# The last chunk's layers as two passes of 128 samples in a DLRM tower kernel

### Which function is being tuned?

```python
e = jnp.stack([tbl_0[ids[:, 0]], ..., tbl_26[ids[:, 26]]], axis=1)     # 2048 x 27 x 128
dot_products = jnp.einsum('bnd,bmd->bnm', e, e)
r, c = np.tril_indices(27, k=-1)
z = dot_products[:, c, r]                                              # 2048 x 351
h = jnp.concatenate([z, dense_ctx], axis=1)                            # 2048 x 367
h = jnp.maximum(h @ W_top1 + b_top1, 0.0)                              # 2048 x 512
h = jnp.maximum(h @ W_top2 + b_top2, 0.0)                              # 2048 x 256
y = h @ W_top3                                                         # 2048 x 1
```

### What was edited?

The last chunk gets two towers, one for each half of 128 samples, each with columns and PSUM banks of its own (the lookups' two banks for the first half, the gathers' two for the second). In `last_order` the splits of the first half come behind ScalarE's loads of the second half, its layers alternate with those of chunk 6 (its layer 1, then chunk 6's layer 2, and so on), and the second half's splits and layers stand at the end. For this chunk the DRAM exchange is laid out by halves, so that a load of one half reads runs of 128 samples. SyncE stores the first half, waits for it, issues all six loads of it, and then its share of the second half's stores and loads. Layers 2 and 3, the ReLUs and the copies of y take their columns and banks from the tower in the same way, and the dense rows of the last chunk come by four small loads; these parts of the diff are left out.

```diff
                    spread(splits_of(c - 1), 0.45, 0.9))
-    first, *others = layers_of(c - 1)
-    order += grams_of(c, 1) + [("store", c, 1), first, ("load", c, None)] + others
-
-    return order + splits_of(c) + layers_of(c)
+    before = layers_of(c - 1)
+    order += grams_of(c, 1) + [("store", c, 1), before[0], ("load", c, 1)] + splits_of(c)
+
+    order += [event for pair in zip(before[1:] + [None], layers_of(c)) for event in pair[::-1] if event is not None]
+    return order + splits_of(c + 1) + layers_of(c + 1)
...
         x_dram = nc.dram_tensor("gram_dram", [2, FIRSTS, FEATURES, GROUP, LANE], fp32, kind="Internal").ap()
+        last_x = x_dram[LAST_CHUNK % 2, :, :, :, :].rearrange("m n s t -> m n (s t)").rearrange("m n (h s t) -> m n h s t", h=HALVES, s=GROUP)
...
         layer_ps = [psum(f"layer_ps{i}") for i in range(LAYER_BANKS)]
+
+        def tower(z_sb, h1_more, h2_one, columns, banks):
+            n = columns.stop - columns.start
+            l1_ps = [banks[o // TILES_PER_BANK][:, o % TILES_PER_BANK * n:(o % TILES_PER_BANK + 1) * n] for o in range(o1_tiles)]
+            h1_sb = [z_sb[:, k, columns] for k in range(K_TILES)] + [h1_more[:, k, columns] for k in range(o1_tiles - K_TILES)]
+            return Tower(z_sb, columns, h1_sb, [h2_one[:, columns], h1_sb[0]], h1_sb[K_TILES][:, 0:n // Y_TILES],
+                         l1_ps, [bank[:, 0:n] for bank in banks], banks[0])
+
+        def final_tower(h):
+            return tower(spare[:, 0:K_TILES, :], spare[:, K_TILES:o1_tiles, :], spare[:, o1_tiles, :],
+                         slice(h * P, (h + 1) * P), (extra_ps, gather_ps)[h])
+
+        usual = tower(z[:, :, :], h1_rest[:, :, :], h2_first[:, :], slice(0, CHUNK), layer_ps)
+
+        final = [final_tower(h) for h in range(HALVES)]
+
+        def tower_of(c):
+            return usual if c < LAST_CHUNK else final[c - LAST_CHUNK]
...
-        def store_sample(engine, p, h, s):
+        def store_sample(engine, p, h, s, last=False):
...
             first = tile * TILE_COLS + of_tile
-            engine.dma_start(x_dram[p, :, :, s, t_half], gram[h][first:first + FIRST_COLS - of_tile:PER_TILE, :, of_tile, :]
+            out = last_x[:, :, h, s, :] if last else x_dram[p, :, :, s, t_half]
+            engine.dma_start(out, gram[h][first:first + FIRST_COLS - of_tile:PER_TILE, :, of_tile, :]
                              ).then_inc(x_written[h], 16)
...
             tile, row, first, n, dist = PAIR_RUNS[k]
-            base = p * FIRSTS * FEATURES * CHUNK + first * CHUNK
+            base = p * FIRSTS * FEATURES * CHUNK + first * CHUNK + to.columns.start
             if dist is None:
...
                 runs, rows_in_run = [[DIAGONAL * CHUNK, n]] + ([[CHUNK, dist]] if dist > 1 else []), dist
-            src = bass.AP(x_dram.tensor, base, runs + [[1, CHUNK]])
-            engine.dma_start(to.z[row:row + n * rows_in_run, tile, :], src).then_inc(ready, 16)
+            src = bass.AP(x_dram.tensor, base, runs + [[1, to.columns.stop - to.columns.start]])
+            engine.dma_start(to.z[row:row + n * rows_in_run, tile, to.columns], src).then_inc(ready, 16)
...
             store_grams(last - 1, 0, 1)
-            load_dense(last, final, final_z_ready)
+            for h in range(HALVES):
+                load_last_dense(h)
             load_z(last - 1, 0)
...
             sp.wait_ge(z_ready, (last - 1) * Z_READS + DMA_FREE)
-            store_grams(last, 1, 0)
-            store_grams(last, 1, 1, SP_SAMPLES)
-            for h in range(HALVES):
-                sp.wait_ge(x_written[h], N_CHUNKS * X_WRITES + DMA_FREE)
+            store_grams(last, 1, 0, last=True)
+            sp.wait_ge(x_written[0], N_CHUNKS * X_WRITES + DMA_FREE)
+            for k in range(len(PAIR_RUNS)):
+                load_pairs(sp, 1, k, final[0], final_z_ready[0])
+            store_grams(last, 1, 1, SP_SAMPLES, last=True)
+            sp.wait_ge(x_written[1], N_CHUNKS * X_WRITES + DMA_FREE)
             for k in SP_RUNS:
-                load_pairs(sp, 1, k, final, final_z_ready)
+                load_pairs(sp, 1, k, final[1], final_z_ready[1])
...
             sp.wait_ge(index_ready[N_CHUNKS % 2], (N_CHUNKS // 2 + 1) * 16)
-            sp.wait_ge(y_stored, 16 * N_CHUNKS + DMA_FREE)
+            sp.wait_ge(y_stored, 16 * (N_CHUNKS + 1) + DMA_FREE)
...
-
-                pe.wait_ge(y_ready, c + 1)
-                for bank in range(LAYER_BANKS):
-                    for j in range(TILES_PER_BANK):
-                        o = bank * TILES_PER_BANK + j
-                        halves = ((w1_hi, z_hi), (w1_hi, z_lo), (w1_lo, z_hi))
-                        products = [(k, w_half, z_half) for k in range(K_TILES) for w_half, z_half in halves]
-                        for n, (k, w_half, z_half) in enumerate(products):
-                            if o == 0 and n % len(halves) == 0:
-
-                                pe.wait_ge(z_split, c * K_TILES + k + 1)
-                            last = nc.tensor.matmul(layer_ps[bank][:, j * CHUNK:(j + 1) * CHUNK],
-                                                    w_half[0:K_ROWS[k], k, o * P:(o + 1) * P],
-                                                    z_half[0:K_ROWS[k], k, :],
-                                                    start=(n == 0), stop=(n == len(products) - 1))
-                    last.then_inc(l1_full, 1)
+                if to is usual:
+                    pe.wait_ge(y_ready, c + 1)
+                elif c == LAST_CHUNK:
+                    pe.wait_ge(lookup_out, lookups_before(N_CHUNKS) + LOOKUP_FREE)
+                else:
+                    pe.wait_ge(gather_out, N_CHUNKS * N_GATHERS + GATHER_FREE)
+                for o in range(o1_tiles):
+                    halves = ((w1_hi, z_hi), (w1_hi, z_lo), (w1_lo, z_hi))
+                    products = [(k, w_half, z_half) for k in range(K_TILES) for w_half, z_half in halves]
+                    for n, (k, w_half, z_half) in enumerate(products):
+                        if o == 0 and n % len(halves) == 0:
+
+                            pe.wait_ge(z_split, c * K_TILES + k + 1)
+                        last = nc.tensor.matmul(to.l1_ps[o], w_half[0:K_ROWS[k], k, o * P:(o + 1) * P],
+                                                z_half[0:K_ROWS[k], k, to.columns],
+                                                start=(n == 0), stop=(n == len(products) - 1))
+                    if o % TILES_PER_BANK == TILES_PER_BANK - 1:
+                        last.then_inc(l1_full, 1)
...
-                    act.wait_ge(l1_full, c * LAYER_BANKS + L1_FREE)
-                nc.scalar.activation(z_hi[:, k, :], to.z[:, k, :], ACT.Copy).then_inc(z_hi_ready, 1)
+                    act.wait_ge(l1_full, min(c, LAST_CHUNK) * LAYER_BANKS + L1_FREE)
+                nc.scalar.activation(z_hi[:, k, to.columns], to.z[:, k, to.columns], ACT.Copy).then_inc(z_hi_ready, 1)
...
                 for s in ACT_SAMPLES:
-                    store_sample(act, 1, 1, s)
+                    store_sample(act, 1, 1, s, last=True)
             def load_last():
-                for h in range(HALVES):
-                    act.wait_ge(x_written[h], N_CHUNKS * X_WRITES + DMA_FREE)
+                act.wait_ge(x_written[1], N_CHUNKS * X_WRITES + DMA_FREE)
                 for k in ACT_RUNS:
-                    load_pairs(act, 1, k, final, final_z_ready)
+                    load_pairs(act, 1, k, final[1], final_z_ready[1])
```

More of the change, by code:

```diff
@@ L109 @@
 LAYERS_AT = (0.66, 0.80, 0.92)
-Tower = namedtuple("Tower", ["z", "h1", "h2", "y"])
+LAST_CHUNK = N_CHUNKS - 1
+Tower = namedtuple("Tower", ["z", "columns", "h1", "h2", "y", "l1_ps", "l2_ps", "y_ps"])
 def merged(*timed):
@@ L246, in dlrm_tower @@
         Y_TILES = 4
[L247 to L254, removed]
+        Y_STEP = P // Y_TILES
         gather_ps = [psum(f"gather_ps{i}") for i in range(GATHER_BANKS)]
@@ L286, in dlrm_tower @@
         z_ready = semaphore("z_ready")
-        final_z_ready = semaphore("final_z_ready")
+        final_z_ready = [semaphore(f"final_z_ready{h}") for h in range(HALVES)]
         z_cleared = semaphore("z_cleared")
@@ L394, in prefetch_index, with load_dense, load_last_dense @@
                 load_index(c, p)
[L396 to L400, removed]
+            def load_dense(c):
+                src = dense_t[:, bass.ds(c * CHUNK, CHUNK)]
+                sp.dma_start(z[PAIR_ROWS:K_ROWS[0], 0, :], src[0:DENSE_ROWS[0], :]).then_inc(z_ready, 16)
+                sp.dma_start(z[PAIR_ROWS:K_ROWS[1], 1, :], src[DENSE_ROWS[0]:DENSE, :]).then_inc(z_ready, 16)
+            def load_last_dense(h):
+                src = dense_t[:, LAST_CHUNK * CHUNK:N_CHUNKS * CHUNK].rearrange("k (s h t) -> k h s t", s=GROUP, h=HALVES)
+                for k, rows_of in ((0, slice(0, DENSE_ROWS[0])), (1, slice(DENSE_ROWS[0], DENSE))):
+                    to = final[h].z[PAIR_ROWS:K_ROWS[k], k, final[h].columns].rearrange("p (s t) -> p s t", s=GROUP)
```

(51 more changed lines are left out.)

### What does the profiler show before the change?

One profiled execution on the slowest core, in us unless ns is written; L12 is line 12 of the kernel. 1 busy time (PEld: TensorE's weight loads), 2 busy tenths in 40 slices (PEclk: granted clock), 3 DMA queues, 4 the chain that ended last, 5 costly groups with the idle time before them and its releaser, 6 DMA issues.

```text
span 544.9 us, 10450 instructions
## 1 busy us (share of the span) xinstructions
PE 410.5 (75%) x4214; PEld 363.5 (67%) x4214; DVE 234.9 (43%) x738; ACT 144.1 (26%) x310; POOL 260.4 (48%) x269
## 2 busy tenths in 40 slices
PE   3625987859778685898968877687878878787677
PEld 3624876758677584787858765586767767576566
DVE  5728784437433353336622643335543245432000
ACT  2332332312232122222323211232223211232432
POOL 6755556455653625435563536326365263642100
PEclk9768899769979987898969889699797887968798
DMA  7957315241613205231333216132151320522220
GB/s 201 229 150 222 89 40 145 46 115 42 144 42 91 57 23 145 53 84 41 99 85 82 67 26 151 30 76 67 26 144 45 70 72 21 145 48 38 63 58 0
DMA packets 69328, 45.97 MB, mean 84 GB/s; under 512 B 53499, under 2 KB 57843, under 8 KB 69281
## 3 DMA queue, kind: packets, MB, share of 16 engines
q1 hardware_dynamic: 59255, 27.82, 21.5%
q0 software_dynamic: 8384, 17.19, 12.6%
q10 hardware_dynamic: 1642, 0.31, 0.3%
HBM read 39.53 MB, written 5.76 MB: 83 GB/s over the span
## 4 chain that ended last, share of the span: by engine, by line
PE 62%; issue 16%; another core or an unknown queue 11%; ACT 5%; DVE 3%; DMA 2%; ACTq 1%; SPq 0%; DVEq 0%
PE lookup_ps L561 32%; PE gram_ps L590 15%; PE gather_ps L546 6%; PE layer_ps L619 4%; PE layer_ps L607 4%; DVE one_hot L838 2%; ACT z L740 1%; DMA gram_dram<-gram 1%; DMA emb<-tbl 1%; DVE table_lo L845 1%; ACT gram L333 1%; ACT emb L691 1%; ACT emb L702 1%; PE layer_ps L628 0%
## 5 line engine op out<-in xcount | busy, mean ns | idle before, releaser
L514 POOL DMA_INDIRECT rows<-tbl,index x256 | 253.9, 992 | 241.4 <-issue 131.0
L838 DVE TENSOR_SCALAR one_hot<-ids_all,row_number 125x256 fp32r<-125x256 int32 x696 | 210.4, 369 | 215.0 <-PE lookup_ps L561 120.5
L561 PE MATMUL lookup_ps<-one_hot,table_hi 125*128 125x256 f32 x680 | 204.5, 328 | 41.0 <-DVE one_hot L838 18.7
L561 PE MATMUL lookup_ps<-one_hot,table_lo 125*128 125x256 f32 x680 | 189.3, 306 | 9.5 <-issue 9.1
L561 PEld LDWEIGHTS lookup_ps<-one_hot,table_hi 125*128 125x128 f32 x680 | 145.2, 214 | 50.6 <-issue 34.6
L561 PEld LDWEIGHTS lookup_ps<-one_hot,table_lo 125*128 125x128 f32 x680 | 146.0, 215 | 16.4 <-issue 16.3
L590 PE MATMUL gram_ps<-emb 128*52 128x54 f32 x2048 | 91.2, 236 | 59.5 <-issue 58.2
L590 PEld LDWEIGHTS gram_ps<-emb 128*52 128x52 f32 x2048 | 74.4, 146 | 77.3 <-issue 71.3
L333 ACT COPY gram<-gram_ps 128x432 f32<-128x432 f32 x64 | 33.2, 518 | 190.2 <-remote 173.5
L702 ACT ACTIVATE emb<-lookup_ps 128x256 f32<-128x256 f32 x85 | 34.9, 415 | 72.8 <-PE lookup_ps L561 35.8
L691 ACT ACTIVATE emb<-gather_ps 128x512 f32<-128x512 f32 x64 | 39.0, 609 | 54.6 <-PE gather_ps L546 44.8
(11 more groups left out here) (40 smaller groups left out, 109.8 us busy)
## 6 DMA issues: line engine op xcount, KB each, us to landing
ids_all<-lookup_ids SPq DMA_DIRECT2D x43, 256.0 KB
gram_dram<-gram SPq DMA_DIRECT2D x62, 87.8 KB
emb<-tbl SPq DMA_DIRECT2D x11, 448.0 KB
rows<-tbl,index POOLq DMA_INDIRECT x256
z<-gram_dram SPq DMA_DIRECT2D x14, 117.0 KB
ids_all<-lookup_ids SPq DMA_DIRECT2D x7, 128.0 KB
z<-gram_dram SPq DMA_DIRECT2D x7, 91.0 KB
emb<-w SPq DMA_DIRECT2D x3, 192.0 KB
```

What stands on the lines that cost most here:

```text
L514: pool.indirect_dma_start(rows[g][:, j * DIM:(j + 1) * DIM], None, tables[f], bass.IndirectOffsetOnAxis(index[p][:, h, f:f + 1], 0)).then_ ...
L561: last = nc.tensor.matmul(lookup_ps[lookup_bank(c, p, k)], table[:, k, row, :], one_hot[(units_before(c) + u) % UNIT_RING][:, r, :], start ...
L838: last = nc.vector.tensor_scalar(one_hot[(units_before(c) + u) % UNIT_RING][:, r, :], table_ids, row_number[0:LOOKUP_PARTS, row:row + 1], ...
```

### What were the times without the change?

| | |
|---|---|
| median of three runs | 547.36 us |
| the profiled execution's own time | 546.72 us |
| its span in the trace | 544.9 us |
| busy: TensorE (PE) | 410.5 us, 75% of the span |
| busy: VectorE, ScalarE, GpSimd | 234.9, 144.1 and 260.4 us |
| mean granted TensorE clock | 0.865 of full speed |
| last copy of grams starts | 519.30 us |
| last layer 1 starts | 531.71 us |

### Faster or slower?

The kernel now needs 4.0% more time.

The changed kernel takes 568.57 us, the median of 10 runs, against 550.34 us for the kernel before, also over 10 runs: 18.2 us or 3.3% more. Leaving out the executions over 1.5% longer than the fastest of their kernel, the changed kernel is 4.0% slower (ratio 1.0398, 95% interval 1.0335 to 1.046), which is some 18 to 25 us. The forecast was 553.2 us with a range of 549 to 560.

A forecast was written before the change was run, and what follows sets the result against it. The last chunk's DRAM exchange and ScalarE's order were taken to set the end. From 530.3 us, first-half and chunk 6 work put the second splits at 541.7, span end near 550.7, 5.8 longer: 553.2 us, range 549.0 to 560.0.

The forecast's parts named there:

- The second pass would save 5 us: Last chunk, final pass: layers 1 and 2 and ReLUs halve, so splits to end falls from 14.2 to some 9 us.
- The other direction: Layer 1 of the last chunk: if 128 columns cost as much as 256, each half adds 3 us, about 559 us.
- Chunk 6's layer 2 would be pushed out of the wait: TensorE's order: the first half's layer 1 goes ahead of chunk 6's layer 2, whose 3.6 us no longer fill the wait.
- The first half would start only behind ScalarE's loads: ScalarE's order: its loads wait for the second-half store and precede the first half's splits, which start about 530.3 us.
- The two copies of y and their stores: Between the passes: two copies of y with stores, 0.61 us each to issue, take 2.0 us; last ReLU and layer 3 0.6.
- SyncE's six early loads would hold back the second half's store: SyncE issues six first-half loads, 3.63 us, before its second-half stores, which land some 2 us later, near 528.

### Why the prediction missed: the way was right, the size a third

The forecast was that splitting the last chunk's layers into two passes of 128 samples makes the kernel slower, 553.2 us with a range of 549 to 560, from 547.36. Measured over 10 runs each, the kernels stand at 550.34 and 568.57 us, 18.2 us apart. The main cause: the added pass is serial work on the end of the kernel, and the pass that follows it is no shorter than the one it replaces. Two runs that had the new exchange through DRAM and chunk 6's layers in their old place, and differed in one pass or two, had 28.1 and 40.6 us of work behind the last copy of grams: the second pass costs 12.5 us. An fp32r product with 128 weight columns costs the same time for 128 moving columns as for 256, and the waits around the two passes leave TensorE at half its clock in both. The tail, from the end of the last copy of grams (out of PSUM, by ScalarE) to the end of the span, grew from 25.1 to 43.4 us, and was 42.6 in a second profile of the changed kernel. "Splits" below are the making of the high and low parts of layer 1's operand, the step ahead of each pass.

Where the 18.3 us come from, by the traces of the two kernels: the first half's splits begin 1.1 us earlier in the tail than the only splits did before; from them to the second half's splits is an added stretch of 18.7 us; from there to the end it takes 14.9 us, 0.7 more than the 14.2 us that the whole chunk took. Half the samples, and no time saved.

Point by point:

- **The second pass would save 5 us, because layer 1 halves to 3.0 us and layer 2 to 1.5.** This is the step that failed. Layer 1 took 7.91 us for the first half and 7.30 for the second, where the whole chunk had taken 6.07. The forecast halved a time by its columns without asking what sets the spacing of two products: with 128 moving columns they stood 0.12 us apart at full clock and 0.21 at half clock, as with 256. In a run with the layer's weights left at 128 columns and 64 columns moving, products stayed 0.21 us apart at 1.2 GHz; with 64 weight columns and 128 moving they were 0.11 apart. So the weight side sets the pace, and halving the samples did not shorten it. The Trainium skill, "TensorE: Matmul & The Clock Gate", section "LDWEIGHTS (loading the stationary operand)", states a time of about P / 1.2 ns for P weight columns. By that formula 128 columns take an estimated 107 ns; the traces agree at 2.4 GHz with 0.11 to 0.12 us, and at 1.2 GHz they show 0.21. Layer 2, in plain float32, did halve at equal clock: 16 products in 1.80 us, 0.11 us each with 128 columns, against 3.67 us for 16, 0.23 us each, with 256 in the kernel before.
- **The other direction was named but undersized.** The forecast gave 559 us for the case that 128 columns cost as much as 256, since it priced layer 1 by a 6.07 us that was partly at full clock. That case is the one that held, and layer 1 took 7.91 and 7.30 us.
- **The clock was left out.** The granted clock was 0.50 over nearly all of both layer 1 passes, after TensorE had stood idle for 6.6 us and had run only layer 3 for 3.1 us. In the kernel before, only the middle 3.4 us of its 6.07 were slow. With dummy products in the two waits the clock stayed at 1.00, the two passes took 3.97 and 4.25 us, chunk 6's layer 2 3.51 instead of 5.88, and the tail fell from 43.4 to 31.9 us. Of these 11.5 us, 1.0 is an earlier start of the first splits (8.74 against 9.76 us into the tail), and 10.5 lie in the layers, where the clock was the difference. The kernel before lost to the half clock too, an estimated 1.5 us (16 products 0.21 us apart where 0.12 is the pace at full clock). So the clock makes about 9 of the 18.3 us, and about 9 are the structure: two passes in series, each at the price of a whole layer 1.
- **Chunk 6's layer 2 would be pushed out of the wait, 3.6 us.** It was, and took 5.88 us at mostly half clock (4.76 in the second profile). With chunk 6's layers put back ahead of the first half's splits, the tail was 40.6 us: only 2.8 less, since the splits start 2.1 us later and the half's layer 2 then meets the half clock.
- **The first half would start only behind ScalarE's loads.** Right: its splits began 9.8 us into the tail (10.5 forecast). With the splits ahead of those loads they began at 5.1 us, and the tail was 38.2 us. The early half did start early then, and the kernel was still far slower than before (median 557.23 us against 543.26 on that chip).
- **The two copies of y and their stores would take 2.0 us between the passes, with 0.6 for the last ReLU and layer 3 ahead of them.** Right: 2.4 us lay between the end of the first half's layer 2 and the second half's splits. These splits waited for ScalarE's order and not for their data, whose loads had been issued by 539.87 us, 18.8 us before (the DMA share was 0.00 over the whole of the first pass).
- **SyncE's six early loads would hold back the second half's store by 2 us.** Right in kind, and 1.2 us in size. With the new exchange kept and a single pass of 256 samples behind it, the tail was 28.1 us and the median 543.62 us against 543.26: the exchange costs at most 3 us.

Sum of the misses in the tail, forecast 30.9 us and measured 43.4: layer 1 4.9 and 4.3, chunk 6's layer 2 2.3, the second half's layer 2 2.2, and all other terms together 1.2 less than forecast.

What stays open: the medians' difference of 18.2 us is the tail's 18.3, but the interval of the ratio, 1.0335 to 1.046, stands for some 18 to 25 us, and on a second chip the medians were only 13.5 us apart (557.54 and 571.06). Whether anything is lost earlier in the kernel can't be told, since that part varies by 20 us between executions. An order with the second half's splits ahead of the copies of y was not run; it bears on the 3.1 us wait between the passes.

### What carries over to other kernels?

Before splitting a matmul to overlap it, read the distance between the starts of two products and ask which side sets it: where weights change with every product, halving the moving columns can buy nothing (0.12 us for 256 as for 128 here), and the split doubles the weight loads. On a short serial tail, count the added pass in full and only subtract what waited before; the wait of the whole chunk here was 2.1 us on TensorE, less than even one pass at full clock (4 us). And give a stage that follows an idle stretch a price at half clock too: layer 1 took 7.3 to 7.9 us here where it takes 4.0 to 4.3 at full clock.

### What did the runs show of the hardware?

- An fp32r product with 128 weight columns took 0.21 us at 1.2 GHz for 64, 128 and 256 moving columns alike; at 2.4 GHz 0.11 to 0.12 us for 128 and for 256. With 64 weight columns and 128 moving it took 0.11 and 0.06 us.
- Dummy products in the waits brought TensorE's granted clock from 0.50 to 1.00 in the layers behind them and took 10.5 us off the stretch from the first splits to the end (33.6 to 23.2 us), while 68 more products ran. The Trainium skill, "TensorE: Matmul & The Clock Gate", section "HAM oscillation — how this bites in real kernels", warns that waits on DMA between short bursts of matmuls throttle the clock again and again. The traces agree for the first pass, with 0.50 behind a wait of 6.6 us. In the second pass the fall came 0.7 us after the products had begun and not in the wait itself (1.00 in its 3.1 us).
- With the splits ahead of the loads, the first pass followed chunk 6's layer 1 after an idle stretch of only 1.95 us and still fell to half clock within its first three products (7.76 us in all). How short a wait still costs the clock is not settled by these runs.
